# Two transformer blocks on eight cores: softmax groups handled two at a time on every engine, cross keys in chunks of 128, cross values in fours

## What was changed

All engines now go through the groups by pairs (`PAIRED` = 2), with n even. On PE: the scores of n and n+1, the transposes of n-2 and n-1 (`TURN` goes from 3 to 2), the dense products of slots n and n+1, the values of n-4 and n-3 if a batch ends there. On ACT: the copy of n-2, the exponentials of n and n+1, the copy of n-1, the dense steps of both slots. On DVE: both maxima, reciprocals, both copies, the dense steps of both slots.

Value products of cross groups are issued for four groups at once (`VALUE_GROUPS`), of self groups for two as before. `probT` gets 6 slots (`TURNED_PROBS`), and the arena 1200 words more for them. Chunks of cross keys are 128, 128 and 105 (`MP` = P).

`TIMETABLE` and `ACT_COPIES` (78 groups instead of 79) are written anew with the same steps, and so is `LOADS`.

```diff
-MP = 121
+MP = P
+VALUE_GROUPS = {"self": 2, "cross": 4}
+TURNED_PROBS = 6
-TURN, VALUES, OUT = 3, 4, 5
+TURN, VALUES, OUT = 2, 4, 5
+PAIRED = 2
 LOADS = """
-    wada w0_cq cond cols x_1 x_0 rows factor_k factor_ctx ident w0_qk factor_v wada_rest w0_f1 wmod w0_v cos
-    w0_o ctx0_0 sin w0_f2 ctx0_1 w0_co
+    factor_k x_1 ident factor_ctx factor_v cols x_0 w0_co cond cos wada rows w0_cq w0_qk sin wada_rest w0_v
+    wmod w0_f2 w0_f1 ctx0_0 ctx0_1 w0_o
 """
 TIMETABLE = """
-  -1: st/0/1/0 silu nm/0/1/0 mod0a st/0/0/0 nm/0/0/0 st/0/3/0 st/0/2/0 t/0/a/0 r1/0/0/0 k/0/a/0 bias/0/3/0 q/0/a/0
-      nm/0/2/0 nm/0/3/0
-   1: bias/0/0/0 foldk foldv t/0/b/0
...
+  -1: st/0/1/0 st/0/0/0 nm/0/1/0 nm/0/0/0 silu st/0/3/0 mod0a t/0/a/0 foldv q/0/a/0 k/0/a/0
+   0: st/0/2/0 v/0/0/0 nm/0/2/0 nm/0/3/0 r1/0/0/0
...
             @block.scalar
-                for n in range(-1, plan.last + 1):
+                for n in range(-PAIRED, plan.last + 1, PAIRED):
                     if 0 <= n - TURN < NG:
                         copy_turned(n - TURN)
-                    if 0 <= n < NG:
-                        exponentials(n)
-                    for step in plan.of["A"][n]:
-                        dense_step(step).then_inc(act_done, 1)
+                    for m in (n, n + 1):
+                        if 0 <= m < NG:
+                            exponentials(m)
+                    if 0 <= n - TURN + 1 < NG:
+                        copy_turned(n - TURN + 1)
+                    for m in (n, n + 1):
+                        for step in plan.of["A"].get(m, []):
+                            dense_step(step).then_inc(act_done, 1)
             @block.vector
-                for n in range(-1, plan.last + 2):
-                    if 0 <= n < NG:
-                        maximum(n)
-                    if 0 <= n - 1 < NG:
-                        invert(n - 1)
-                    if 0 <= n - TURN < NG:
-                        copy_turned(n - TURN)
-                    for step in plan.of["D"][n]:
-                        dense_step(step).then_inc(dve_done, 1)
+                for n in range(-PAIRED, plan.last + 2, PAIRED):
+                    for m in (n, n + 1):
+                        if 0 <= m < NG:
+                            maximum(m)
+                    for m in (n - PAIRED, n - PAIRED + 1):
+                        if 0 <= m < NG:
+                            invert(m)
+                    for m in (n - TURN, n - TURN + 1):
+                        if 0 <= m < NG:
+                            copy_turned(m)
+                    for m in (n, n + 1):
+                        for step in plan.of["D"].get(m, []):
+                            dense_step(step).then_inc(dve_done, 1)
             @block.tensor
                 def values(n):
-                    if g % 2 == 0:
+                    batch = range(n + 1 - VALUE_GROUPS[kind], n + 1)
+                    if (g + 1) % len(batch):
                         return
...
-                    for m in (n - 1, n):
+                    for m in batch:
 
                         e, count = plan.copied[m]
                         pe.wait_ge(probT_ready[e], count)
...
-                    for products in zip(value_products(n - 1), value_products(n)):
-                        for acc, vals, probs, start, stop in products:
-                            mm = nc.tensor.matmul(acc, vals, probs, start=start, stop=stop)
+                    for m in batch[::2]:
+                        for products in zip(value_products(m), value_products(m + 1)):
+                            for acc, vals, probs, start, stop in products:
+                                mm = nc.tensor.matmul(acc, vals, probs, start=start, stop=stop)
-                for n in range(-1, plan.last + 1):
-                    if 0 <= n < NG:
-                        scores(n)
-                    if 0 <= n - TURN < NG:
-                        transposes(n - TURN)
-                    for step in plan.of["L"][n]:
-                        dense_step(step).then_inc(dense_ready, 1)
-                    if 0 <= n - VALUES < NG:
-                        values(n - VALUES)
+                for n in range(-PAIRED, plan.last + 1, PAIRED):
+                    for m in (n, n + 1):
+                        if 0 <= m < NG:
+                            scores(m)
+                    for m in (n - TURN, n - TURN + 1):
+                        if 0 <= m < NG:
+                            transposes(m)
+                    for m in (n, n + 1):
+                        for step in plan.of["L"].get(m, []):
+                            dense_step(step).then_inc(dense_ready, 1)
+                    for m in (n - VALUES, n - VALUES + 1):
+                        if 0 <= m < NG:
+                            values(m)
```

More of the change, by code:

```diff
@@ new lines @@
+  13: r1/0/3/0 mod0b t/0/a/1
+  14: cv/0/0/1 q2/0/a/0 v/0/3/0
+  15: n1/0/2/0! cv/0/1/0
+  16: ck/0/0/1!
+  18: n1/0/3/0! b1/0/2/0
+  19: b1/0/3/0 qs/0/0/1
+  21: o1/0/2/0
+  22: st/0/2/1 cv/0/1/1
+  23: nm/0/2/1
+  24: o1/0/3/0 st/0/3/1
+  25: qs/0/1/0 bias/0/3/1 ck/0/1/1 ws/1/0/0!
+  27: nm/0/3/1
+  28: t/0/b/1 bias/0/1/1
+  30: ws/1/0/1!
+  32: ck/0/2/0
+  33: r2/0/0/0 n2/0/0/0
+  35: b2/0/0/0
+  36: q2/0/b/0
+  37: o2/0/0/0 qs/0/1/1
+  38: bias/0/2/1 st/0/0/2 ws/1/0/2
+  39: bias/0/0/2
+  41: ws/1/0/3
@@ new lines @@
+  43: nm/0/0/2
+  44: ck/0/2/1!
+  45: ws/1/0/4 qs/0/2/0 cv/0/2/0
+  46: ws/1/0/5! qs/0/2/1 cv/0/2/1
+  50: n2/0/1/0!
+  51: ws/1/0/6 r2/0/1/0 b2/0/1/0
+  52: o2/0/1/0
+  53: st/0/1/2 bias/0/1/2
+  54: cv/0/3/0 nm/0/1/2
+  55: t/0/a/2
+  56: f1/0/a/0 f1/0/a/1 f1/0/a/2 f1/0/a/3 f2/0/1/0 f2/0/0/0 f2/0/0/1 st/1/0/0 f2/0/1/1 st/1/1/0 nm/1/0/0
+  58: ws/1/0/7 nm/1/1/0 ck/0/3/0 t/1/a/0
+  60: k/1/a/0! k/1/a/1!
+  61: k/1/a/2 q/1/a/0 q/1/a/1!
+  62: q/1/a/2! q/1/a/3 k/1/a/3! v/1/1/0 cv/0/3/1
+  63: qs/0/3/0
@@ new lines @@
+  64: v/1/0/0
+  65: r2/0/2/0 ck/0/3/1
+  66: r1/1/0/0 bias/1/0/0 v/1/1/1 r1/1/0/1 n2/0/2/0!
+  67: r1/1/1/0
+  68: cst/1/0/0
+  69: v/1/0/1 n1/1/0/0
+  70: r1/1/1/1
+  71: cnm/1/0/0 n1/1/0/1! b2/0/2/0 o1/1/0/0
+  72: n1/1/1/0!
+  74: o2/0/2/0 ct/1/0/0 n1/1/1/1 o1/1/0/1 bias/1/1/0 st/0/2/2
+  75: st/1/0/1 qs/0/3/1 bias/1/0/1
+  76: nm/1/0/1 ct/1/0/1 o1/1/1/0 o1/1/1/1 st/1/1/1 nm/1/1/1
+  77: t/1/a/1
+  78: q2/1/a/0
+  80: q2/1/a/1
+  81: ck/1/0/0!
+  82: nm/0/2/2
+  83: qs/1/0/0! bias/1/1/1 ck/1/0/1 ks/1/0/0
@@ new lines @@
+  98: ks/1/0/7!
+  99: k/1/b/0 qs/1/1/0! q/1/b/0! qs/1/0/3! n2/1/0/0!
+ 100: ct/1/1/0 cv/1/0/5 o2/1/0/0
+ 101: q/1/b/1! ct/1/1/1! k/1/b/1! k/1/b/2!
+ 102: k/1/b/3 q/1/b/2! q/1/b/3! bias/1/3/0 r2/1/0/1
+ 103: v/1/3/0 r1/1/2/0
+ 104: v/1/2/0 v/1/3/1 v/1/2/1 qs/1/1/1
+ 105: cv/1/1/0 ck/1/1/0
+ 106: r1/1/2/1
+ 107: ck/1/1/1! n2/1/0/1 r1/1/3/0
+ 108: n1/1/2/0! ks/1/1/0 ks/1/1/1
+ 109: ck/1/1/2
+ 110: o2/1/0/1 cst/1/2/0 n1/1/2/1
+ 111: ck/1/1/3
+ 112: o1/1/2/0 ks/1/1/2 r1/1/3/1
+ 113: n1/1/3/0 cnm/1/2/0 ks/1/1/3! ck/1/1/4 cv/1/1/1
@@ new lines @@
+ 145: o2/1/2/0 ks/1/3/2 qs/1/3/1
+ 146: cv/1/3/1 ck/1/3/4 ks/1/3/3 ck/1/3/5
+ 147: ks/1/3/4 n2/1/2/1 ck/1/3/6
+ 148: f2/1/1/0 ks/1/3/5 o2/1/2/1 st/1/2/2 qs/1/3/2
+ 149: r2/1/3/0 nm/1/2/2 cv/1/3/2 qs/1/3/3 ks/1/3/6
+ 150: cv/1/3/3
+ 151: t/1/c/2 bias/1/2/2 ck/1/3/7
+ 153: r2/1/3/1 cv/1/3/4
+ 155: ks/1/3/7
+ 156: n2/1/3/0 cv/1/3/5
+ 161: f1/1/c/0 n2/1/3/1!
+ 164: o2/1/3/0 o2/1/3/1
+ 165: f2/1/0/1
+ 166: st/1/3/2
+ 168: f2/1/1/1
+ 169: f1/1/c/1
+ 170: nm/1/3/2
+ 171: t/1/d/2
+ 172: f2/1/2/0
+ 173: f2/1/2/1
@@ L363, in place @@
                 self.prompt.add(steps[-1])
-ARENA = 41964
+ARENA = 43164
 def spread(ap, shape):
```

214 lines of the change are left out of this document (61 added, 153 removed), and 6 rows, old and new, of the table ACT_COPIES.

## What the kernel has to compute

```python
# block 0: 16 heads of 16
x = x + attend(q, k, v of modulate(ln(x))) @ W_proj + b_proj             # self: 100 keys
x = x + attend(h2 @ W_q, ctx @ W_k, ctx @ W_v) @ W_out + b_out           # cross: 361 keys
x = x + gelu_tanh(h3 @ W_fc1 + b_fc1) @ W_fc2 + b_fc2
# block 1: 16 heads of 64, rotary positions on queries and keys, context normalised first
x = attn(a, a) + x                                                       # self: 100 keys
x = attn(adaln(x), ln(context)) + x                                      # cross: 361 keys
x = gelu(adaln(x) @ ff_w1 + ff_b1) @ ff_w2 + ff_b2 + x

def attend(q, k, v): return softmax(q @ k.T * d ** -0.5) @ v
```

## The kernel as it stood

| | before |
|---|---|
| median of 3 runs | 507.1 us |
| profiled execution | 509.8 us |
| its span on the slowest core (core 4) | 508.0 us |
| spans of the cores | 490.2 to 508.0 us |
| PE busy | 458.0 us, 90% |
| PEld busy | 365.2 us, 72% |
| DVE busy | 286.9 us, 56% |
| ACT busy | 291.8 us, 57% |
| POOL busy | 194.3 us, 38% |

### One profiled run, no edit

How to read it: one execution, slowest core, us unless ns; L and a number is a source line. 1 busy time by engine, 2 the same in 40 slices (tenths; PEclk the granted TensorE clock), 3 DMA queues, 4 the chain that set the end, 5 groups by cost and what they waited for, 6 DMA issues and landing times.

```text
span 508.0 us, 10300 instructions; the slowest of 8 cores (490.2 to 508.0 us)
## 1 busy us (share of the span) xinstructions
PE 458.0 (90%) x3536; PEld 365.2 (72%) x3536; DVE 286.9 (56%) x730; ACT 291.8 (57%) x941; POOL 194.3 (38%) x234
## 2 busy tenths in 40 slices
PE   2579898988899989898899999889999999999997
PEld 2569786765677877576777868767777877777776
DVE  2334435555334348556597575757779785766531
ACT  1273757665446453665575754756675568775832
POOL 3101013241511038623376615835435836454200
PEclk9997979999658999999899998989999999999999
DMA  7960005705110000300100040100001000000001
GB/s 201 311 179 10 2 0 171 226 1 156 43 42 1 1 1 1 113 2 2 29 2 1 1 141 35 30 1 2 1 2 30 3 0 2 1 1 2 1 1 34
DMA packets 10958, 22.65 MB, mean 45 GB/s; under 512 B 3912, under 2 KB 7224, under 8 KB 9500
## 3 DMA queue, kind: packets, MB, share of 16 engines
q1 hardware_dynamic: 10908, 22.00, 14.8%
HBM read 21.58 MB, written 0.41 MB: 43 GB/s over the span
## 4 chain that ended last, share of the span: by engine, by line
PE 73%; ACT 10%; DVE 8%; issue 4%; POOL 3%; DMA 1%; SPq 0%; POOLq 0%; ACTq 0%; DVEq 0%
PE dense L1210 41%; PE score L1399 11%; PE turned L1413 10%; PE features_out L1460 8%; ACT arena L974 6%; DVE arena L1012 2%; DVE arena L1085 2%; POOL arena L764 1%; POOL arena L765 1%; DMA arena<-in_condT 1%; PE dense L1331 1%; ACT arena L881 1%; PE dense L1274 1%; DVE arena L1087 1%; ACT arena L984 1%
## 5 line engine op out<-in xcount | busy, mean ns | idle before, releaser
L1210 PE MATMUL dense<-arena 128*100 128x256 f32 (+9 forms) x928 | 208.3, 374 | 14.7 <-ACT arena L831 9.8
L1210 PEld LDWEIGHTS dense<-arena 128*128 128x128 f32 (+5 forms) x928 | 157.2, 197 | 38.0 <-DVE kc L1194 9.8
L974 ACT ACTIVATE arena<-score,arena 100x361 f32<-100x361 f32 (+1 forms) x256 | 115.1, 463 | 84.1 <-DVE arena L1012 74.8
L1012 DVE TENSOR_REDUCE arena<-score 100x1 f32<-100x361 f32 (+1 forms) x160 | 84.4, 533 | 73.5 <-PE score L1399 72.8
L764 POOL TENSOR_TENSOR arena<-arena 128x361 f32<-128x361 f32 (+1 forms) x56 | 60.0, 1072 | 81.3 <-DVE arena L1087 79.2
L1413 PEld LDWEIGHTS turned<-arena 100*121 100x121 f32 (+2 forms) x512 | 66.2, 179 | 23.2 <-issue 19.2
L1413 PE MATMUL turned<-arena 100*121 100x100 f32 (+2 forms) x512 | 82.4, 285 | 0.0
L1460 PE MATMUL features_out<-arena 121*64 121x100 f32 (+5 forms) x1024 | 61.9, 267 | 3.2 <-issue 2.1
L1460 PEld LDWEIGHTS features_out<-arena 121*64 121x64 f32 (+5 forms) x1024 | 44.3, 128 | 25.5 <-issue 20.7
L765 POOL TENSOR_TENSOR arena<-arena 128x361 f32<-128x361 f32 (+1 forms) x56 | 59.1, 1055 | 4.4
L984 ACT COPY arena<-turned 121x300 f32<-121x300 f32 (+1 forms) x79 | 33.7, 426 | 46.1 <-PE turned L1413 46.1
(11 more groups left out here) (69 smaller groups left out, 431.8 us busy)
## 6 DMA issues: line engine op xcount, KB each, us to landing
arena<-in_w_f SPq DMA_DIRECT2D x4, 1024.0 KB, 12.0
arena<-in_ctxT SPq DMA_DIRECT2D x4, 270.8 KB, 11.1
arena<-in_wada SPq DMA_DIRECT2D x1, 1024.0 KB, 12.1
arena<-in_wmod SPq DMA_DIRECT2D x1, 1024.0 KB, 17.4
arena<-in_w_q SPq DMA_DIRECT2D x1, 1024.0 KB, 6.3
arena<-in_w_k SPq DMA_DIRECT2D x1, 1024.0 KB, 9.3
arena<-in_w_v SPq DMA_DIRECT2D x1, 1024.0 KB, 12.2
arena<-in_w_o SPq DMA_DIRECT2D x1, 1024.0 KB, 15.6
```

The source lines that it names most:

```text
L974: ins = nc.scalar.activation(prob[:, n % PROBS, k * keys:(k + 1) * keys], score[0:N, n % SCORE_BANKS, k * keys:(k + 1) * keys], ACT.Exp, b ...
L1012: nc.vector.tensor_reduce(negmax[:, n % PROBS, 0:heads], score[0:N, n % SCORE_BANKS, 0:heads * keys].rearrange("p (h k) -> p h k", h=heads ...
L1210: mm = nc.tensor.matmul(out_, stationary, moving, start=(n == 0), stop=(n == len(pairs) - 1))
```

## A guess before measuring

PE sets the time, its clock included. From the profiled 508.0 us span, 7, 9, 1, 2 and 7 come off: 482.0, plus 1.8 around it is 483.8, less 0.8 towards the median gives 483.0; range 469 to 499.

## Timing with the edit

The edit saved 3.4% of the run time.

The changed kernel takes 490.85 us (median of 4 runs, 488.2 to 492.64); the kernel before took 507.19 beside it (4 runs). The ratio is 0.966, 95% interval 0.963 to 0.970. The profiled execution took 488.2 us, its slowest core 486.3. The forecast was 483.0 with a range of 469 to 499.

What follows compares the result with a forecast made beforehand.

Steps and rivals of the forecast that it cites:

- rival A: Copies and evictions on ACT only move, so little of the order's gain remains: 493 us, chance 0.20.
- step (1): Cross values in fours on PE: 32 value blocks fewer, each saving a change of array layout; 7 us, bounds 3 to 12.
- step (3): Order on ACT and DVE, both maxima then both exponentials: 9 of 15.7 us of scores' waits go, bounds 4 and 15.7.
- (4): Values read probT two or more groups after the copy, so their wait on copies goes: 1 us, 0 to 3.
- step (6): Timetable, first loads, ACT copies: 1 us at the start, 1 off the rope wait; together 2 us, bounds -4 and +4.
- step (2): Both groups' transposes together on PE, one double block behind the scores: costs nothing, gains nothing by itself.
- step (5): Cross keys in chunks of 128: the same 361 columns loaded per group, so cost nothing, bounds 1 us either way.
- step (7): PE's clock: the slowest core loses 20 us to it instead of 27.4, 7 us less; bounds 0 and 17.
- B: The clock decides: 473 us if early gaps vanish on all cores, chance 0.12; 490 if the loss stays 27.
- C: Slower by bunching: dense products wait for ACT's evictions in 23 double slots, 34 us, giving 517; chance 0.07.
- D: Idle time ahead of blocks is not real and the chain stays as long: no change, 507 us, chance 0.04.
- drain rule: Changing the tiling mode, not just the tile, drains TensorE; so each value block less is a drain less.

Runs made afterwards that it cites:

- run 4: Changed kernel with cross values in twos instead of fours: 477.8 us span times clock, ratio to before 0.995.
- run 2: Changed kernel with cross keys in chunks of 121, 121 and 119 again: 473.7 us span times clock, ratio to before 0.992.
- run 5: Changed kernel with chunks of 121 and values in twos, leaving the order by pairs with its timetable, copies and loads: 480.9 us span times clock, ratio 1.010.
- run 6: Kernel before, with its loops, timetable, copies and loads, plus chunks of 128 and cross values in fours: 480.4 us span times clock, ratio 0.993.
- Run 9: Changed kernel with ACT doing copy, exponential, copy, exponential in a pair: 469.7 us span times clock, ratio to before 0.984.
- run 3: Kernel before with only chunks of 128, 128 and 105: 476.4 us span times clock, no device ratio.
- run 10: Changed kernel with first loads reordered so that wada comes early: 466.0 us span times clock, 489.96 us device time, ratio to before 0.955.
- run 12: Changed kernel with first loads reordered so that wada and wmod come early: 462.6 us span times clock, 486.92 us device time, ratio to before 0.958.
- run 7: Changed kernel with the timetable and ACT copies of before: 485.2 us span times clock, ratio to before 1.012.
- run 11: Changed kernel with two transposes of activations moved a pair later: 470.7 us span times clock, ratio to before 0.980.
- run 8: Changed kernel with the three loops of before, TURN 3 and one step moved a slot later: 579.6 us device time, 501 to 520 us span times clock.
- run 1: Changed kernel again, no edit: 468.7 us span times clock, 500.05 us device time, ratio to before 0.978.

## Review

### Why the prediction was right, and where it was not

The direction, the range and the bound were right: PE sets the time, and the change made it 16.3 us shorter (forecast 24). But the median of 490.85 lies outside the 477 to 489 that had a chance of 0.50 and stands in the reach of rival A; that it lies within the range owes something to luck. In full-speed time the terms (1), (3), (4) and (6) promised 7 + 9 + 1 + 2 = 19 us and the change brought 480.8 - 468.2 = 12.6. Span times clock was to be 460 to 466 on all cores; it is 466.6 to 470.3. The sum was put together wrongly, and the errors partly cancelled: 9 + 3 us were promised for parts that gave nothing together, and nothing for chunks, which gave 3 to 5. The steps, forecast and measured:

- **Fours, step (1): 7 us.** Measured 9.3 in the changed kernel (run 4) and 7.2 with chunks of 121 (run 2 against run 5), inside the bounds of 3 to 12. The size was right, and the mechanism, fewer changes of array layout, is at most a part of it. The idle time ahead of the values' loads fell from 20.7 to 6.8 us, below the 12 that I gave as the sign, but it is 12.5 already with values in twos (run 4), so only some 5.5 us of the fall belong to the fours; and the direct entries into scores took 4.4 of these back. The rest of the gain is PE's shorter busy time and shorter waits for ACT and DVE, which the step did not name. It also missed a condition: in the old order fours cost 4.0 us (run 6).
- **Both transposes, step (2): nothing.** No run splits them from the rest; this stays open. The idle time ahead of them stayed, as said (19.2 to 17.1 us).
- **Order of maxima and exponentials, step (3): 9 us, and the 3 us of steps (4) and (6).** This is the step that failed. The order with timetable, copies and loads gave 0 (run 5). The chain in a dense-free pair was read rightly: 2.75 us measured, 2.85 forecast. But I took 9 of the 15.7 us off on the strength of one sparse pair, for waits spread over the whole kernel, and took it that a wait removed is time gained. Waits for exponentials fell by 3.6 us in the changed kernel and by 5.0 in run 5, not by 9, and other waits of PE grew by as much: the first product's by 3.7 and 4.8 us, the rest in small pieces. Run 9 prices the copy's place on ACT by itself at 1 us or nothing. How the 0 of run 5 divides between order, timetable and loads is not settled.
- **Chunks of 128, step (5): nothing, 1 us either way.** Wrong: 4.4 us in the kernel before, 5.2 in the changed one (runs 3 and 2), 3.1 with values in twos (run 4 against run 5). I compared the loads of 121 with those of 119 columns and reasoned that the columns stay 361. The view of loads by form of the kernel before has one more row, which I did not use:

```profile
L1331 PEld LDWEIGHTS dense<-arena 100*128 100x128 f32 x80 | 9.2, 146 | 2.5 <-issue 1.6
```

It is the nearest row of all: transposes of float32 with 128 columns, at 146 ns against 195. The price of the edit stood there.
- **Start, part of step (6): 1 us gained.** The first scores came 0.74 us earlier, as forecast, with foldv already done. Runs 10 and 12 show that up to 5.9 us more lay there: the new order of loads gave back much of what the better order of products won. The new wait for a first load, which the prediction named as a sign of being wrong, came in small: 13.5 us in place of 9.8. The rope wait, which was to lose 1 of its 3.0 us, is 3.7.
- **The clock, step (7): 7 us of the slowest core.** Its loss fell from 27.4 to 486.3 - 469.3 = 17.0 us, by 10 us, between the profiled executions. But that of before stood 2.7 us above its median, and that of after was the fastest of four; in the other three the slowest core loses 19.0 to 22.1 us. By the medians, with the span 1.8 and 1.9 us below the device time, the loss goes from about 24.6 to about 20.7: an estimate of 4 us. The even spread on the other side was not foreseen: the fastest core loses 3 us more than before.
- **Rivals.** A's time, 493, is nearer to the median of 490.85 than the forecast is, and so is its sign, span times clock near 470 with waits of dense products (6.9 us for DVE). Its ground, that copies and evictions only move, is what the idle time shows; its sum is not what happened, since it kept half of step (3) and had nothing for chunks. B is out: the slowest core of each of the four executions had 0.955 to 0.965. C did not come in the changed kernel; it did in runs 7 and 11, where steps sit in slots that do not suit the loops. D is out, since runs 3 and 4 each move the time.

The drain rule that I weighed from the Trainium skill, TensorEngine Tiling (Array Packing), Key Properties, is in line with run 4: the products are the same 1024, and each block less is worth 0.29 us. The run does not single the rule out, since PE's waits for ACT and DVE fell as well.

### What to carry to other kernels

Take busy and idle time of the engine that bounds the kernel apart, on cores of the same clock. Waits that a new order removes count only if the idle time falls as a whole; here one wait fell by 5.0 us and the idle time did not. Price a change of shape by the row whose operation and shape are those of after, even if it stands on another line of the kernel, and not by the nearest width. An order written out for one loop structure belongs to it: swap either without the other, and here one way cost 16.7 us (run 7) and the other more (run 8).

### What was not expected of the hardware

- Loads of the probabilities for their transposes, in float32, take 144 ns with 128 columns, 195 to 201 with 121 or 119 and 174 with 105, in four kernels (before, changed, runs 2 and 3), and those of L1331, with 128 columns too, 146 in the kernel before. Loads of 128 columns for ordinary products do not show it (the rounded ones of cv took 183 ns with 121 columns and 188 with 128). The Trainium skill, TensorE: Matmul & The Clock Gate, Weight-path perf modes, says that a fast weight load is on with 128 weights and a type that is not FP32. The width agrees with these rows, the type does not: the loads that gained are float32, and the rounded ones did not gain. The measurement decides here. No row names the mode of a load, so why 128 columns load faster stays open.
- In run 1 a granted clock near 0.81 held for some 150 us, in stretches where PE was busy 57.3 of 60 us. It is neither of the two levels, 1.2 and 2.4 GHz. It takes cores by twos, 0 and 1, 2 and 3, 4 and 5, 6 and 7: in all 122 executions of the experiments either both cores of such a pair had a mean clock below 0.93 or neither had. In run 4's profiled execution cores 0 and 1 had 0.81 from 100 to 200 us while cores 2 and 3 of the same die had 1.00 (core 3 0.91 in the last 20). All 6 executions of the changed kernel on that chip had at least one such pair, and 13 of the 23 of the kernel before. The Trainium skill, TensorE: Matmul & The Clock Gate, Part 1, tells of a peak-current limit that takes a whole die to 13/16 of the clock. 13/16 is 0.81, and on this the rows agree; that it takes a whole die they do not, since pairs of cores go alone. What share of it the denser kernel causes was not tried.
